# Expert results scattered onto the residual by adding DMAs, in place of a gather stage

## The edit

The gating stage appends to each row scattered into `exp_rows` its token number (rows of 264 elements, `EXT`, in place of 256). The residual goes to `sums_out`. In the expert stage VectorE copies the token numbers of a tile to `ids`, and GpSimd issues one indirect DMA per tile that adds the tile's results onto the rows of `sums_out` that `ids` names; it waits for the add two tiles earlier. Two rings of two become rings of four. Each list gets a whole tile of padding more, whose token numbers point to 256 spare rows of `sums_out`, so there are 212 tiles. At the end two DMAs copy `sums_out` to `out`, one half each. The last stage is gone.

```diff
-CAP = NP + P
-TILES = 2 * NT + X
-RING = 7
+CAP = NP + 2 * P
+TILES = 2 * NT + 2 * X
+RING = 4
...
-    x3_rows = dram("x3_rows", [NP, D])
-    exp_rows = dram("exp_rows", [X * CAP + X * P, D])
-    y_rows = dram("y_rows", [TILES * P, D])
+    sums_out = dram("sums_out", [NP + 2 * P, D])
+    exp_rows = dram("exp_rows", [X * CAP + X * P, EXT])
...   s9, ScalarE
+                        act.activation(moved[:, b, D:D + 1].bitcast(I32), token_i[:, ds(t, 1)], ACT.Copy).then_inc(moved_done, 1)
...   s9, VectorE
-                        v.tensor_scalar(mask_all[:, ds(t, 1), :].rearrange("p o x -> p (o x)"), rank[:, b, :], 2.0, None, ALU.is_lt)
-                        v.tensor_copy(place_all[:, ds(t, 1), :].rearrange("p o x -> p (o x)"), place[:, b, :]).then_inc(place_step, 1)
...   s10, GpSimd
-                    pool.wait_ge(filled, 1)
-                    for e in range(X):
-                        pool.indirect_dma_start(out=exp_rows[:, :], in_=zeros[:, :], in_offset=None,
-                                                out_offset=bass.IndirectOffsetOnAxis(ap=fill[:, e:e + 1], axis=0)).then_inc(zeros_out, 16)
+                    pool.wait_ge(filled, 4)
+                    for k in range(2):
+                        for e in range(X):
+                            pool.indirect_dma_start(out=exp_rows[:, :], in_=blank[:, k, e, :], in_offset=None,
+                                                    out_offset=bass.IndirectOffsetOnAxis(ap=fill[:, k, e:e + 1], axis=0)).then_inc(zeros_out, 16)
...   s10, VectorE
+                    then(v.memset(blank[:, :, :, :], 0.0))
...
-                    then(v.tensor_tensor(place_all[:, :, :], place_all[:, :, :], shift[:, :].unsqueeze(1).broadcast_to([P, NT, X]), ALU.add))
-                    then(v.tensor_tensor(place_all[:, :, :], place_all[:, :, :], mask_all[:, :, :], ALU.mult))
-                    then(v.tensor_reduce(both[:, :], place_all[:, :, :], AX.X, ALU.add))
-                    then(v.tensor_reduce(second[:, :], place_all[:, :, :], AX.X, ALU.max))
-                    then(v.tensor_tensor(slots[:, :, 0], both[:, :], second[:, :], ALU.subtract))
-                    then(v.tensor_copy(slots[:, :, 1], second[:, :]))
...   s11
+            def copy_out(eng, k):
+
+                for b in range(2):
+                    eng.wait_ge(y_out[b], 16 * (TILES // 2))
+                half = slice(k * (NP // 2), (k + 1) * (NP // 2))
+                eng.dma_start(out[half, :].rearrange("(q r) d -> q (r d)", r=16),
+                              sums_out[half, :].rearrange("(q r) d -> q (r d)", r=16)).then_inc(copied, 16)
+                eng.wait_ge(copied, 32)
...   s11, SyncE
-                        sp.dma_start(y_rows[ds(t * P, P), :], y[:, b, :]).then_inc(y_out[b], 16)
+                    with sp.Fori(0, TILES // RING - 1) as i:
+                        for s in range(RING):
+                            sp.wait_ge(ids_kept, i * RING + s + 1)
+                            load(i * RING + s + RING, s % 2, s)
+                    copy_out(sp, 0)
...   s11, GpSimd
+                    def add_to_out(t, i, s):
+
+                        pool.wait_ge(ids_kept, t + 1)
+                        wait_past(pool, y_out[s % 2], i * 32 + s // 2 * 16)
+                        pool.sem_inc(out_go, 1)
+                        pool.indirect_dma_start(out=sums_out[:, :], in_=y[:, s, :], in_offset=None,
+                                                out_offset=bass.IndirectOffsetOnAxis(ap=ids[:, s:s + 1], axis=0),
+                                                compute_op=ALU.add).then_inc(y_out[s % 2], 16)
...   s11, VectorE
-                        wait_past(v, y_out[b], 16 * i)
-                        v.tensor_tensor(y[:, b, :], psY[b], b2_now[:, b, :], ALU.add).then_inc(y_done, 1)
+                        wait_past(v, y_out[b], r * 32 + s // 2 * 16 - 16)
+                        v.tensor_tensor(y[:, s, :], psY[b], b2_now[:, b, :], ALU.add).then_inc(y_done, 1)
+                        v.tensor_copy(ids[:, s:s + 1], rows[:, s, D:D + 1].bitcast(I32)).then_inc(ids_kept, 1)
...   s12 is removed, with
-                        for j in range(2):
-                            pool.indirect_dma_start(out=got[:, s, j, :], out_offset=None, in_=y_rows[:, :],
-                                                    in_offset=bass.IndirectOffsetOnAxis(ap=staged[:, s, j:j + 1], axis=0)).then_inc(gathered[s], 16)
```

More of the change, by code:

```diff
@@ L1479, in gnn_kernel @@
         b2 = at(ctx, "exp_b2", [P, X, D])
-        slots = at(ctx, "slots", [P, NT, 2], I32)
         tile_row = at(ctx, "tile_row", [1, TILES], I32)
@@ L1514, in gnn_kernel @@
             place = at(st, "s9_place", [P, 2, X])
+            slots = at(st, "s9_slots", [P, NT, 2], I32)
             both = at(st, "s9_both", [P, 2, 1])
@@ L1517, in gnn_kernel @@
             staged = at(st, "s9_staged", [P, 2, 2], I32)
-            moved = at(st, "s9_moved", [P, 2, D])
+            moved = at(st, "s9_moved", [P, 2, EXT])
+            token_i = at(st, "s9_token_i", [P, NT], I32)
             psX = [bank(st, f"s9_psX{b}", D) for b in range(2)]
@@ L1542, in step @@
                         sp.wait_ge(x3_done, t + 1)
-                        sp.dma_start(x3_rows[ds(t * P, P), :], x3[:, b, :]).then_inc(x3_out[b], 16)
+                        sp.dma_start(sums_out[ds(t * P, P), :], x3[:, b, :]).then_inc(x3_out[b], 16)
                     load(0, 0)
@@ L1578, in scatter @@
                     def scatter(t, b):
-                        pool.wait_ge(moved_done, 2 * t + 2)
+                        pool.wait_ge(moved_done, 3 * t + 3)
                         pool.sem_inc(scatter_go, 1)
@@ L1588, in _ @@
                                        base=0, pattern=[[1, P]], channel_multiplier=-1).then_inc(const_i, 1)
+                    pool.iota(token_i[:, :], pattern=[[P, NT]], base=0, channel_multiplier=1).then_inc(const_i, 1)
                     pool.wait_ge(const, 3)
@@ L1635, in move @@
                         act.activation(staged[:, b, :], slots[:, ds(t, 1), :].rearrange("p o j -> p (o j)"), ACT.Copy).then_inc(moved_done, 1)
-                        act.activation(moved[:, b, :].rearrange("p (k c) -> p k c", k=HALVES), sums[:, :, ds(t * P, P)], ACT.Copy).then_inc(moved_done, 1)
+                        act.activation(moved[:, b, 0:D].rearrange("p (k c) -> p k c", k=HALVES), sums[:, :, ds(t * P, P)], ACT.Copy).then_inc(moved_done, 1)
+                        act.activation(moved[:, b, D:D + 1].bitcast(I32), token_i[:, ds(t, 1)], ACT.Copy).then_inc(moved_done, 1)
                     hold(0, 0)
                     hold(1, 1)
+                    act.wait_ge(const_i, 4)
+                    for b in range(2):
+                        act.activation(moved[:, b, D + 1:EXT], window[:, 0:EXT - D - 1], ACT.Copy)
                     exp_below(0, 0)
@@ L1746, in assign @@
                         if not isinstance(t, int) or t > 0:
-                            v.wait_ge(place_step, 5 * t)
+                            v.wait_ge(place_step, 4 * t)
                         v.tensor_tensor(place[:, b, :], psC[b][:, 0:X], count[:, :], ALU.add).then_inc(place_step, 1)
                     def count_on(t, b):
-                        v.wait_ge(place_step, 5 * t + 1)
+                        v.wait_ge(place_step, 4 * t + 1)
                         v.tensor_tensor(count[:, :], count[:, :], psC[b][:, X:2 * X], ALU.add).then_inc(place_step, 1)
-                        v.tensor_copy(place_all[:, ds(t, 1), :].rearrange("p o x -> p (o x)"), place[:, b, :]).then_inc(place_step, 1)
                     def of_chosen(t, b):
-                        v.wait_ge(place_step, 5 * t + 3)
+                        v.wait_ge(place_step, 4 * t + 2)
                         v.tensor_tensor(place[:, b, :], place[:, b, :], mask[:, b, :], ALU.mult).then_inc(place_step, 1)
                     def two_places(t, b):
-                        v.wait_ge(place_step, 5 * t + 4)
+                        v.wait_ge(place_step, 4 * t + 3)
                         v.tensor_reduce(both[:, b, :], place[:, b, :], AX.X, ALU.add)
@@ L1764, in note @@
                     def note(t, b):
-                        v.wait_ge(place_step, 5 * t + 5)
+                        v.wait_ge(place_step, 4 * t + 4)
                         v.sem_inc(noted_go, 1)
@@ L1811, in last_places @@
                         note(t, b)
-                    v.wait_ge(const_i, 3)
+                    v.wait_ge(const_i, 4)
                     v.tensor_scalar(lower[:, :, :], lower_i[:, :, :], 0.5, None, ALU.is_gt).then_inc(const, 1)
@@ L1836, in gnn_kernel @@
         with ExitStack() as st:
-            zeros = at(st, "s10_zeros", [P, D])
+            blank = at(st, "s10_blank", [P, 2, X, EXT])
+            rest = at(st, "s10_rest", [P, 2, EXT])
             line_i = at(st, "s10_line_i", [P, 1], I32)
+            rest_i = at(st, "s10_rest_i", [P, 2], I32)
             line = at(st, "s10_line", [P, 1])
+            fill = at(st, "s10_fill", [P, 2, X], I32)
```

(174 more changed lines are left out.)

4 lines of the change are left out of this document (removed).

## What the kernel has to compute

```python
def _L1_ffn_ref(x, Wg, bg, W1, b1, W2, b2):        # x: 12500 x 256, E = 8, H = 512, K = 2
    gate_scores = x @ Wg + bg
    _, idx = jax.lax.top_k(gate_scores, K)
    mask = jax.nn.one_hot(idx, E, dtype=x.dtype).sum(axis=-2)
    h = jax.nn.gelu(jnp.einsum('td,edh->teh', xf, W1) + b1[None], approximate=False)
    y = jnp.einsum('teh,ehd->ted', h, W2) + b2[None]
    out = jnp.einsum('ted,te->td', y, mf)
x = x + _L1_ffn_ref(_layernorm(x, axis=-1), ...)
```

## The kernel as it stood

| | us |
|---|---|
| median of 3 runs | 7400.06 |
| lowest to highest | 7392.71 to 7400.68 |
| the profiled execution's own time | 7403.76 |
| its span in the profile | 7402.0 |
| TensorE busy | 5065.7 |
| GpSimd busy | 4019.2 |

### Its profile

The page is one execution under the profiler, slowest core; times in us unless marked ns, Lnnn a source line. Parts: engine busy times, 40 slices in busy tenths (PEclk is TensorE's granted clock), DMA queues, the critical chain, the costliest instruction groups (busy, mean ns, idle before and its releaser), DMA issues. The chain is left out here.

```text
span 7402.0 us, 130762 instructions
## 1 busy us (share of the span) xinstructions
PE 5065.7 (68%) x27158; PEld 4300.1 (58%) x27158; DVE 4229.5 (57%) x12806; ACT 2171.7 (29%) x5921; POOL 4019.2 (54%) x4739
## 2 busy tenths in 40 slices
PE   9945555555555799966267777777776666699950
PEld 4445555555555699953156666656565544699950
DVE  5565555555555433345577777777777777433333
ACT  3300000000000133323134444444444444466640
POOL 1167777777777300002377777777777377200037
PEclk9977777777777899978677667776777655799985
DMA  7843333333333211107544444444444333222247
GB/s 295 319 128 105 105 104 105 104 105 104 105 104 105 82 53 52 52 27 213 167 115 113 114 113 115 113 114 113 112 114 112 114 111 111 78 70 71 70 122 196
DMA packets 432705, 856.27 MB, mean 116 GB/s; under 512 B 99091, under 2 KB 278627, under 8 KB 419078
## 3 DMA queue, kind: packets, MB, share of 16 engines
q0 software_dynamic: 179568, 497.45, 24.3%
q1 hardware_dynamic: 210614, 228.31, 9.9%
q10 hardware_dynamic: 42336, 128.87, 4.7%
HBM read 615.20 MB, written 239.07 MB: 115 GB/s over the span
## 5 line engine op out<-in xcount | busy, mean ns | idle before, releaser
L1069 POOL DMA_INDIRECT s_rows<-xp_table,s_index x1664 | 1642.4, 987 | 506.9 <-issue 453.0
L323 POOL DMA_INDIRECT s_rows<-rel_table,s_staged x1664 | 1580.5, 950 | 535.0 <-issue 492.2
L352 PE MATMUL s_part<-s_pick,s_rows 128*128 128x128 f32 x6656 | 1193.7, 353 | 922.6 <-DMA s_rows<-rel_table,s_staged 696.2
L352 PEld LDWEIGHTS s_part<-s_pick,s_rows 128*128 128x128 f32 x6656 | 1104.8, 259 | 1012.1 <-DVE s_pick L360 962.8
L1190 PE MATMUL s_part<-s_pick,s_scaled 128*128 128x128 f32 x6656 | 1422.2, 374 | 377.7 <-DVE s_scaled L1346 359.6
L1190 PEld LDWEIGHTS s_part<-s_pick,s_scaled 128*128 128x128 f32 x6656 | 1205.8, 266 | 563.7 <-issue 282.1
L373 DVE TENSOR_TENSOR sums<-sums,s_part 128x256 f32 x1666 | 702.7, 422 | 930.1 <-PE s_part L352 749.7
L1361 DVE SCALAR_TENSOR_TENSOR sums<-sums,s_old_share,s_part 128x256 f32 x1666 | 794.4, 477 | 408.9 <-PE s_part L1190 255.6
L1103 ACT ACTIVATE s_apart<-window,s_local 128x128 f32<-128x128 f32 x1664 | 531.7, 390 | 1148.8 <-PE s_part L1190 1097.2
L1346 DVE TENSOR_TENSOR s_scaled<-s_rows,s_share 128x256 f32<-128x256 f32 x1664 | 690.1, 415 | 82.5 <-issue 81.4
L2126 POOL DMA_INDIRECT s_got<-y_rows,s_staged x196 | 191.0, 975 | 834.4 <-ACT s_staged L2100 776.3
(11 more groups left out here) (306 smaller groups left out, 6458.4 us busy)
## 6 DMA issues: line engine op xcount, KB each, us to landing
rel_table<-s_rows ACTq DMA_DIRECT2D x98, 1024.0 KB, 4.2
s_rows<-rel_table,s_staged POOLq DMA_INDIRECT x1664, 2.8
s_rows<-xp_table,s_index POOLq DMA_INDIRECT x1664
s_rows<-exp_rows SPq DMA_DIRECT2D x204, 128.0 KB, 2.0
y_rows<-s_y SPq DMA_DIRECT2D x204, 128.0 KB, 1.7
s_x<-in_x SPq DMA_DIRECT2D x196, 128.0 KB, 2.2
s_mid<-mid_rows SPq DMA_DIRECT2D x98, 256.0 KB
x_rows<-s_x SPq DMA_DIRECT2D x196, 128.0 KB, 1.7
```

The source lines that it names most:

```text
L323: pool.indirect_dma_start(out=rows[:, s, :], out_offset=None, in_=rel_table[:, :], in_offset=bass.IndirectOffsetOnAxis(ap=staged[:, 2 * s ...
L352: mm = pe.matmul(part[s % PARTS][:, k, :], rows[:, s, k * P:(k + 1) * P], pick[:, s % PICKS, :], start=True, stop=True)
L1069: pool.indirect_dma_start(out=rows[:, b * BATCH + s, :], out_offset=None, in_=xp_table[:, :], in_offset=bass.IndirectOffsetOnAxis(ap=index ...
```

## Forecast, written ahead of the run

It took the last stage to end the kernel alone, GpSimd busy and TensorE nearly idle, and the expert stage to be TensorE-bound. 7400 - 262 + 30 + 14 + 5 + 62 = 7249, say 7250 us, between 7210 and 7315.

## Measured

The kernel now needs 2.2% less time.

| | before | after |
|---|---|---|
| median, us | 7400.37 | 7232.97 |
| lowest to highest, us | 7392.71 to 7401.36 | 7228.53 to 7234.66 |
| the profiled execution's own time, us | 7403.76 | 7234.66 |
| its span, us | 7402.0 | 7231.9 |
| GpSimd busy, us | 4019.2 | 4166.1 |

The ratio of after to before is 0.9775, with a 95% interval of 0.9758 to 0.9792: 167 us less, 2.3% faster.

The account below looks back on a forecast made before the run.

Parts of the forecast that it names:

- last stage gone: End of the kernel: removing the last stage, from the last expert store near 7140 to 7402, takes away 262 us.
- earlier stages, gating included: Gating stage: two vector writes per tile go, but GpSimd's two 1.1 us scatters set most of its pace; counted as nothing.
- stage between gating and experts: Before the expert stage: eight more padding scatters add 10 us and longer row arithmetic 4 us.
- eight more expert tiles: Expert stage: eight more tiles at 3.73 us each add 30 us on the path.
- last adds, until the copy starts: End of the expert stage: one landing of the last add stays on the path, 5 us.
- copy to the output: After the adds: 12.8 MB copied from DRAM with nothing overlapping, 62 us at 208 GB/s.
- The adds hide: Expert stage: one add issued per 3.73 us, two in flight, so each may take up to 7.4 us unseen.
- The rival, adds of 11 us each: Expert stage: two in flight give 5.5 us per tile, kernel ends near 7625 us; chance of slower 0.09.
- The padding: Eight more expert tiles, 30 us, plus eight more padding scatters, 10 us, and longer row arithmetic, 4 us, all on the path.

## Review

### Why the time fell by 167 us, and where the prediction stood

The prediction was 7250 us, between 7210 and 7315; the kernel took 7233 where the kernel before took 7400. The terms, each as forecast and as the two profiled executions show it (their spans differ by 170 us, the medians by 167):

| term | forecast, us | measured, us |
|---|---|---|
| last stage gone | -262 | 7402.0 - 7139.85 = -262 |
| earlier stages, gating included | 0 | -0.5 |
| stage between gating and experts | +14 | 35.0 - 17.8 = +17 |
| eight more expert tiles | +30 | 796.2 - 767.8 = +28 |
| last adds, until the copy starts | +5 | 7190.0 - 7184.85 = +5 |
| copy to the output | +62 | 7231.9 - 7190.0 = +42 |

**The main cause: the last stage stood alone at the end and is gone, and its work now runs where GpSimd was idle.** The forecast took the stage at its full length, and that held. With that stage alone taken from the kernel before, the time fell from 7398.6 to 7147.9 us, by 251 (one execution, which had reached its expert stage 4.5 us later than the profiled one of before). In the two profiled executions the new parts take 92 us back: 17 + 28 + 5 + 42.

**The adds hide; right.** The forecast allowed 7.4 us for one add, two tiles of 3.7 us, and guessed that an add lands in up to twice the 2.4 to 3.5 us of plain ones. With one add in flight the trace shows 4.1 us to the landing and 4.8 us from start to start. With two in flight the adds can then follow each other every 2.4 us, an estimate from that run (the changed kernel's last two started 1.85 us apart), so a tile's 3.7 us cover them. Leaving all adds out gave only 4.7 us, 7228.3 for 7233.0. The rival, adds of 11 us each, fell. But with a single add in flight the same kernel took 7470.9 us, 72 us slower than before: the change's gain rests on the second add in flight. The Trainium skill's page "DMA: Bandwidth & Descriptors" (Anatomy of one DMA) fits a transfer issued by GpSimd as 2.0 us plus the bytes over 436 GB/s; an estimate from it for the 128 KB of an add is 2.3 us. The gating stage's plain scatters of before, of as many bytes, landed in 2.4 us at the median, which agrees; the last stage's gathers, in heavier traffic, took 3.5, and an add 4.1.

**The padding; nearly right, and it is the price of the second add.** A token belongs to two different experts, so a tile of each can name the same row of `sums_out`. The whole tile of padding between two experts' lists keeps two such tiles from being in flight together. The same page (Rules for kernel authors) says that an accumulating DMA reads its destination and writes it later, and that another write landing in between is lost; no run here lets two adds to one row overlap, so no trace shows it. Forecast were 30 us for the tiles and 14 between the stages. The tiles took 28. The time between the stages grew by 17: the eight more scatters took about the 10 forecast, but the first scatter started 6.8 us later where the forecast had 4 us of longer arithmetic. In those 6.8 lie 3.6 us of clearing a tile of 4224 elements per partition, which it did not name. With the adds left out, taking the padding away as well saved 40.9 us (7187.4 for 7228.3). With one add in flight and no padding the kernel took 7424.8 us: sparing the 46 us that padding costs there does not make up for the slower pace.

**The copy; the step that was mis-sized.** Forecast were 62 us, from the 208 GB/s that the last stage sustained. The copy took 41.5 us to land, 12.8 MB at 309 GB/s, with the DMA engines at 0.92. The 199 GB/s of the last stage were not the DMA engines' limit: they stood at 0.71 there, and GpSimd issued the 196 gathers nearly without a pause, one per 1.28 us, of which it was busy 0.97. The rate of a stage that something else paces is a lower bound. That explains most of the gap and not all of it: 199 / 0.71 is 280 GB/s, an estimate for engines that never idle, and gives 46 us. The copy also moved more per busy time (306 / 0.92 = 333 GB/s); no run varied its row size to say why. These 20 us are more than the distance between 7250 and 7233, and the 3 us that the padding scatters and their arithmetic took beyond the forecast go against them. With the copy alone left out the kernel took 7200.0, only 33 us less, since some 6 us of the program's end then follow the last add, which otherwise lie under the copy.

**The gating stage; right in the result, its reason only in part.** The forecast counted nothing for two vector writes less per tile, as GpSimd with two scatters of 1.1 us sets most of the pace. VectorE was busy 304 for 316 us of 440 and GpSimd 347 in both, and the stage's last scatter started 0.5 us earlier than before. But a scatter held GpSimd 0.97 us and not 1.1, and two of them are 1.9 of the 4.6 us of a tile; GpSimd's busy time is 79% of the stretch with everything else that it does there. What sets the rest of the pace no run took apart.

### What to carry to other kernels

A stage that runs alone at the end costs its whole length; look for an engine that idles in the stage before, and ask per tile whether the moved work fits its time: here 1.6 us of GpSimd in 3.7, and a round trip of 4.8 us shared by two in flight. Work out the depth from the round trip before choosing it: at depth one the same idea lost 72 us. When a new transfer is priced from a rate in the trace, check first what paced that rate, by the DMA share beside it.

### What the runs showed of the hardware that was not expected

An adding scatter takes far more of the DMA engines than a plain store or a plain scatter of as many bytes. From 6500 to 6900 us the queues of the kernel before moved loads and stores, those of the changed kernel loads (q1) and adds (q0): packets, MB, share of 16 engines. The third is the gating stage of before, from 5900 to 6340 us, where that queue moved plain scatters; their median landing follows.

```profile
q1 hardware_dynamic: 30940, 28.17, 22.6%
```

```profile
q0 software_dynamic: 15460, 14.08, 31.2%
q1 hardware_dynamic: 15408, 14.47, 13.5%
```

```profile
q0 software_dynamic: 9070, 24.78, 16.2%
...
exp_rows<-s_moved,s_staged POOLq DMA_INDIRECT x190, 2.4
```

The loads alone take 13.5%, so the plain stores took about 22.6 - 13.5 = 9.1%, and the adds, of as many bytes, 31.2%: 3.4 times as much. That it is the adding, and not the scattering, is seen in the third: 0.162 x 440 / 24.78 = 2.9 us of all 16 engines per MB for plain scatters, and 0.312 x 400 / 14.08 = 8.9 for the adds, 3.1 times as much. GpSimd too is held longer by an add, 1.55 us at the median for 0.95 of a gather and 0.97 of a plain scatter.

A copy from DRAM to DRAM in rows of 16 KB moved 309 GB/s, each byte read and written, which is half as much again as the last stage of before reached with its loads, gathers and stores together.
